# Attention in a hybrid layer: values' products in two halves over three buffers of exponentials, statistics moved, the split of keys and queries moved to GpSimd

### What is the reference?

```python
x = x + rotate_and_quantise(layernorm(x))      # a first mixing layer
x = x + experts(layernorm(x))                  # 8 experts, top 2: square(relu(h @ w1)) @ w2
q, k, v = heads(layernorm(x))                  # 16 heads of 8
x = x + (softmax(q @ k.T / sqrt(8)) @ v) @ Wo.T + bo
x = x + experts(layernorm(x))
```

### What does the change do?

1. `PB` gets a third buffer. A step's values' product is made in two halves of 256 queries, one in the next step behind two score fills and one in the step after that; `first_pass` and the scores change places.
2. The low part of keys and queries was a second ScalarE operation on the bank, with a bias and a mask as scale. Now GpSimd multiplies the copied keys or queries by the mask, and adds as before.
3. Mean and inverse deviation of the attention's layer norm are computed by VectorE beside the first expert layers, a block late, and kept in `mv2` and `rs2`; before, this was done in the last expert block and within the attention steps.
4. The places of three side tasks move: one "out" task, the copy of `acc`, and the normalising of rows for the next sequence.

The core of the diff:

```diff
-        PB = sb("PB", [P, 2, HG, BLK])
+        PB = sb("PB", [P, 3, HG, BLK])
...
-    if kk == (3 if g else 1):
+    if kk == 3:
         return "out", 2 * G - 1
...
# GpSimd, split_out
+                mask = nmq if task % 2 else nmk
+                pl.tensor_tensor(tr[:, task % 2, :], qf[:, task % 2, :], mask.broadcast_to([P, BLK]), ALU.mult
+                                 ).then_inc(G_("high_masked"), 1)
+                pl.wait_ge(G_("high_masked"), 4 * G + task + 1)
                 pl.tensor_tensor(dst, qf[:, task % 2, :], tr[:, task % 2, :].bitcast(F32), ALU.add
                                  ).then_inc(G_("qk_split"), 1)
...
# ScalarE, proj_out and the steps
-                act.activation(qf[:, q, :], bank, ACT.Identity, bias=bias, scale=DH ** -0.5 if q else 1.0)
-                act.activation(tr[:, q, :], bank, ACT.Identity, bias=low_bias, scale=low_scale
+                act.activation(qf[:, q, :], bank, ACT.Identity, bias=bias, scale=DH ** -0.5 if q else 1.0
                                ).then_inc(G_("act_taken" if G else "qkp_taken"), 1)
...
-                    if j == 0 and s >= 2:
-                        act.wait_ge(G_("pv_done"), s - 1)
-                    act.activation(PB[:, s % 2, j, :], scores, ACT.Exp).then_inc(G_("act_taken"), 1)
-                    if j == 2 and s % 8 == 0 and s:
+                    if j == 0 and s >= 3:
+                        act.wait_ge(G_("pv_done"), s - 2)
+                    act.activation(PB[:, s % 3, j, :], scores, ACT.Exp).then_inc(G_("act_taken"), 1)
+                    if j == 2 and s % 8 == 1 and s > 1:
                         acc_out(s // 8 - 1)
...
# VectorE: expert blocks, attention_start, the steps
+                    if f == 0 and n and e == 6:
+                        attention_stats(n - 1)
+                    if f == 0 and n and e == 7:
+                        attention_rsqrt(n - 1)
...
-                    layer_norm(2, 0)
-                elif e == 2:
-                    ln_stats(1)
+                    ln_norm(2, 0)
                 elif e == 3:
-                    ln_rsqrt()
                     ln_norm(2, 1)
...
-                if 0 <= G < GROUPS - NG and g < 2:
-                    if kk == 8:
-                        ln_stats(2 * b + 2 + g)
-                    if kk == 10:
-                        ln_rsqrt()
-                    if kk == 12:
-                        ln_norm(2, 2 * b + 2 + g)
+                if 0 <= G < GROUPS - NG and g < 2 and kk == 6:
+                    ln_norm(2, 2 * b + 2 + g)
+                if G == 3 and kk == 8:
+                    attention_stats(NBLK - 1)
+                if G == 3 and kk == 10:
+                    attention_rsqrt(NBLK - 1)
...
# TensorE, times_values(s, half) and the steps
+                n = slice(half * BLK // 2, (half + 1) * BLK // 2)
                 for j in range(HG):
-                    ins = pe.matmul(acc[RB * j:RB * (j + 1), :], Vg[:, G % 2, t, j, :], PB[:, s % 2, j, :],
-                                    start=(t == 0), stop=(t == TPB - 1))
-                ins.then_inc(G_("pv_done"), 1)
+                    ins = pe.matmul(acc[RB * j:RB * (j + 1), n], Vg[:, G % 2, t, j, :], PB[:, s % 3, j, n],
+                                    start=(t == 0 and half == 0), stop=(t == TPB - 1), skip_group_check=True)
+                if half:
+                    ins.then_inc(G_("pv_done"), 1)
...
             for s in range(STEP0, STEP1):
-                if s > 0:
-                    times_values(s - 1)
                 fill_for_act(s)
+                if s > 1:
+                    times_values(s - 2, 1)
                 if s >= 0:
                     scores(s, 3)
+                if s + 1 < STEP1 - STEPS:
+                    first_pass(s + 1, 0)
                 if 0 <= s + 1 < STEP1:
                     scores(s + 1, 0)
-                if s + 1 < STEP1 - STEPS:
-                    first_pass(s + 1, 0)
+                if s > 0:
+                    times_values(s - 1, 0)
                 fill_for_max(s + 1)
                 if 0 <= s + 1 < STEP1:
                     scores(s + 1, 1)
-                    scores(s + 1, 2)
                 if s + 1 < STEP1 - STEPS:
                     first_pass(s + 1, 1)
-            times_values(STEP1 - 1)
+                if 0 <= s + 1 < STEP1:
+                    scores(s + 1, 2)
+            times_values(STEP1 - 2, 1)
+            times_values(STEP1 - 1, 0)
+            times_values(STEP1 - 1, 1)
```

More of the change, by code:

```diff
@@ L49, in __init__ @@
     def __init__(self, eng, sem):
-        self.eng, self.sem, self.n, self.base = eng, sem, 0, 0
+        self.eng, self.sem, self.n = eng, sem, 0
     def __call__(self, ins):
@@ L54, in __call__ @@
         ins.then_inc(self.sem, 1)
[L55 to L67, removed]
+        self.eng.wait_ge(self.sem, self.n)
 GROUPS = B * NG
@@ L158, in hybrid_layer @@
         tr = sb("tr", [P, 2, BLK], F32R)
-        mbias = sb("mbias", [P, 2 * NG + 1])
         wqh = sb("wqh", [P, NG, P], F32R)
@@ L204, in hybrid_layer @@
         rs = sb("rs", [P, LNA * TPK])
+        mv2 = sb("mv2", [P, NBLK * TPK, 2])
+        rs2 = sb("rs2", [P, NBLK * TPK])
         nt = sb("nt", [P, LNA * TPK])
@@ L282, in hybrid_layer @@
             "act_filled", "act_taken", "max_filled", "max_taken", "pv_done", "acc_stored",
-            "qkp_done", "qkp_taken", "qk_split", "mx_ready", "qs_ready",
+            "qkp_done", "qkp_taken", "qk_split", "high_masked", "mx_ready", "qs_ready",
             "ot_done", "o_normed", "obt_done", "obt_stored", "wo_done", "x_added", "x_biased",
@@ L552, in attention_start @@
                     act.wait_ge(G_("qs_ready"), 1)
[L553 to L557, removed]
                 elif e in (1, 5):
@@ L575, in proj_out @@
                 bias = bqs[:, g:g + 1] if q else bqk[:, NG + g:NG + g + 1]
-                low_bias = mbias[:, g:g + 1] if q else mbias[:, NG + g:NG + g + 1]
-                low_scale = mbias[:, 2 * NG:2 * NG + 1] if q else nmk
                 if G == 0:
@@ L662, in ln_rsqrt, with attention_stats, attention_rsqrt, ln_apply @@
                 rsqrt(ve[:, 0:tiles], rs[:, 0:tiles], nt[:, 0:tiles])
-            def ln_apply(n, dst, k):
+            def attention_stats(n):
+                tiles = slice(TPK * n, TPK * (n + 1))
+                for i in range(TPK):
+                    ins = dve.bn_stats(st[:, i, :], x[:, ds(n * BLK + i * D, D)])
+                link(ins)
+                dve.memset(pad[:], 0.0)
+                for i in range(TPK):
+                    ins = dve.bn_aggr(mv2[:, TPK * n + i, :], st[:, i, :])
+                link(ins)
+                link(dve.tensor_scalar(ve[:, 0:TPK], mv2[:, tiles, 1], LN_EPS, None, ALU.add))
+            def attention_rsqrt(n):
+                rsqrt(ve[:, 0:TPK], rs2[:, TPK * n:TPK * (n + 1)], nt[:, 0:TPK])
+            def ln_apply(n, dst, k, mean=mv, scale=rs):
                 for i in range(TPK):
                     c = k * TPK + i
-                    ins = dve.tensor_scalar(dst[:, i, :], x[:, ds(n * BLK + i * D, D)], mv[:, c, 0:1],
-                                            rs[:, c:c + 1], ALU.subtract, ALU.mult)
+                    ins = dve.tensor_scalar(dst[:, i, :], x[:, ds(n * BLK + i * D, D)], mean[:, c, 0:1],
+                                            scale[:, c:c + 1], ALU.subtract, ALU.mult)
                 ins.then_inc(G_("h_ready"), 1)
@@ L676, in ln_norm @@
                     dve.wait_ge(*h_turned(kind - 1, NBLK - 1))
-                ln_apply(n, hb, 0)
+                if kind == 2:
+                    ln_apply(n, hb, n, mv2, rs2)
+                else:
+                    ln_apply(n, hb, 0)
             def layer_norm(kind, n):
@@ L1246, in first_pass, with times_values @@
                 ins.then_inc(G_("max_filled"), 1)
-            def times_values(s):
+            def times_values(s, half):
                 G, kk = divmod(s, STEPS)
                 t = kk % TPB
[L1252 to L1256, removed]
+                if half == 0:
+                    pe.wait_ge(*act_taken("exp", s, HG - 1))
+                    if kk == 0:
+                        pe.wait_ge(G_("vg_ready"), G + 1)
+                    if t == 0 and s:
+                        pe.wait_ge(G_("acc_stored"), s // 8)
+                n = slice(half * BLK // 2, (half + 1) * BLK // 2)
                 for j in range(HG):
-                    ins = pe.matmul(acc[RB * j:RB * (j + 1), :], Vg[:, G % 2, t, j, :], PB[:, s % 2, j, :],
-                                    start=(t == 0), stop=(t == TPB - 1))
-                ins.then_inc(G_("pv_done"), 1)
+                    ins = pe.matmul(acc[RB * j:RB * (j + 1), n], Vg[:, G % 2, t, j, :], PB[:, s % 3, j, n],
+                                    start=(t == 0 and half == 0), stop=(t == TPB - 1), skip_group_check=True)
+                if half:
+                    ins.then_inc(G_("pv_done"), 1)
             def fill_for_act(s):
```

### What does the profiler show before the change?

One profiled execution on the slowest core, in us unless ns is written; L12 is line 12 of the kernel. 1 busy time (PEld: TensorE's weight loads), 2 busy tenths in 40 slices (PEclk: granted clock), 3 DMA queues, 4 the chain that ended last, 5 costly groups with the idle time before them and its releaser, 6 DMA issues.

```text
span 1543.7 us, 21738 instructions
## 1 busy us (share of the span) xinstructions
PE 1344.5 (87%) x7955; PEld 733.1 (47%) x7955; DVE 1110.5 (72%) x2581; ACT 925.4 (60%) x1749; POOL 156.2 (10%) x136
## 2 busy tenths in 40 slices
PE   2879999888888889888888888888888888999999
PEld 1568988753222323332223332223332222789898
DVE  7587878778678676686685777876876870578786
ACT  1146666542566676665676767676766676565655
POOL 1022000030111100101101011101001000000000
PEclk8789999985687897886887989997988896899999
DMA  4100000000000000000000000000000000000000
GB/s 162 30 1 1 1 1 1 1 1 1 0 1 1 1 0 1 0 1 0 1 0 1 1 1 0 1 1 1 0 1 1 1 1 1 1 15 8 15 8 15
DMA packets 6120, 10.83 MB, mean 7 GB/s; under 512 B 1907, under 2 KB 3574, under 8 KB 5878
## 3 DMA queue, kind: packets, MB, share of 16 engines
q1 hardware_dynamic: 6014, 9.45, 1.8%
HBM read 7.28 MB, written 2.10 MB: 6 GB/s over the span
## 4 chain that ended last, share of the span: by engine, by line
PE 74%; DVE 12%; ACT 11%; issue 2%; DMA 0%; SPq 0%; ACTq 0%; DVEq 0%
PE acc L1258 20%; PE six L1091 14%; PE six L1231 10%; DVE mxp L919 7%; PE six L1080 6%; PE six L1082 5%; PE six L1081 5%; PE misc L1231 5%; ACT PB L630 4%; ACT tr L584 3%; PE six L1244 3%; ACT SC L583 2%; PE misc L1080 1%; DVE rs L649 1%; PE six L1197 1%
## 5 line engine op out<-in xcount | busy, mean ns | idle before, releaser
L919 DVE TENSOR_REDUCE mxp<-six 128x2 f32<-128x1024 f32 x512 | 616.4, 1223 | 237.0 <-PE six L1244 232.9
L630 ACT ACTIVATE PB<-six 128x512 f32<-128x512 f32 x682 | 383.4, 602 | 149.6 <-PE six L1231 89.7
L1231 PE MATMUL six<-Q,K 32*128 32x512 f32 x682 | 299.3, 550 | 77.2 <-ACT tr L584 38.0
L1258 PE MATMUL acc<-PB,Vg 128*32 128x512 f32 x2048 | 330.2, 722 | 0.7 <-ACT PB L630 0.7
L1244 PE MATMUL six<-K,Q 32*128 32x512 f32 x1024 | 291.3, 569 | 25.3 <-DVE mxp L919 23.5
L1231 PEld LDWEIGHTS six<-Q,K 32*128 32x128 f32 x682 | 114.1, 206 | 299.5 <-ACT PB L630 171.3
L1091 PEld LDWEIGHTS six<-w2s,PB 128*128 128x128 f32 x2048 | 246.9, 192 | 9.6
L1091 PE MATMUL six<-w2s,PB 128*128 128x128 f32 x2048 | 250.7, 276 | 0.0
L630 ACT ACTIVATE PB<-misc 128x512 f32<-128x512 f32 x342 | 206.1, 603 | 55.7 <-PE six L1231 46.7
L523 ACT ACTIVATE PB<-six 128x512 f32<-128x512 f32 x256 | 151.5, 599 | 145.5 <-PE six L1082 125.6
L1231 PE MATMUL misc<-Q,K 32*128 32x512 f32 x342 | 186.2, 545 | 36.5 <-ACT tr L584 17.4
(11 more groups left out here) (232 smaller groups left out, 1148.2 us busy)
## 6 DMA issues: line engine op xcount, KB each, us to landing
x<-in_x SPq DMA_DIRECT2D x4, 512.0 KB, 5.7
SC<-in_w_om SPq DMA_DIRECT2D x1, 2048.0 KB, 14.3
out<-x SPq DMA_DIRECT2D x8, 256.0 KB, 2.0
VH<-in_w SPq DMA_DIRECT2D x1, 1024.0 KB, 9.4
Vg<-in_wqs SPq DMA_DIRECT2D x1, 256.0 KB, 7.2
Vg<-in_wks SPq DMA_DIRECT2D x1, 256.0 KB, 6.1
cst<-in_cst SPq DMA_DIRECT2D x1, 81.5 KB, 3.1
nwb<-in_nw SPq DMA_DIRECT2D x1, 64.0 KB
```

Of the source, the lines that this page charges most:

```text
L630: act.activation(PB[:, s % 2, j, :], scores, ACT.Exp).then_inc(G_("act_taken"), 1)
L919: dve.reduce_max(dst, taken_slot("max", s, i).rearrange("p (a n) -> p a n", a=2), AX.X).then_inc(G_("max_taken"), 1)
L1231: pe.matmul(bank, K[rows, G % NG, t * P:(t + 1) * P], Q[rows, G % NG, u * BLK:(u + 1) * BLK], start=True, stop=True).then_inc(G_("act_fill ...
L1258: ins = pe.matmul(acc[RB * j:RB * (j + 1), :], Vg[:, G % 2, t, j, :], PB[:, s % 2, j, :], start=(t == 0), stop=(t == TPB - 1))
```

### How long did it take before?

| | us |
|---|---|
| median of 3 runs (lowest, highest) | 1551.6 (1544.62, 1563.46) |
| profiled execution: its own time | 1545.49 |
| its span | 1543.7 |
| busy: PE, DVE, ACT, POOL | 1344.5, 1110.5, 925.4, 156.2 |

### What was expected?

The prediction took an ordered loop through TensorE's values product and the exponentials to bound attention, then VectorE. 1552 - 65 (plain steps) - 40 (projection steps) - 5 (statistics) gave about 1442 us, range 1375 to 1510.

### Faster or slower?

Run time went down by 14.7%.

The changed kernel takes 1325.17 us (median of four runs, 1321.59 to 1329.44) against 1555.11 us before: a ratio of 0.8525, 95% interval 0.8465 to 0.8586. The prediction said 1442 us, with a range of 1375 to 1510 us.

What follows compares the result with a forecast made beforehand.

Steps and rivals of the forecast that it cites:

- plain step: Attention step without projection, 3.31 us: about 0.5 us off each of some 200, 100 us, 65 us after remaining stalls.
- Projection steps: Attention steps with a key or query projection, 4.38 us at full clock: 56 give 0.75 us each, about 40 us.
- What bounds a step after: In plain attention steps VectorE becomes the bound: two maxima, 2.45 us, and 2.7 to 2.8 us with side work.
- The product in halves: Values' product leaves attention's ordered loop: one half a step late ahead of the scores, the other behind two score fills.
- the feared way: In attention, doubled values' matmuls at near whole fixed cost add up to 1.06 us, 256 times: about 1590 us; slower 0.05.
- GpSimd's second operation: In projection steps GpSimd has time for about 1.3 us more, while ScalarE loses its second pass of 0.77 us.
- Statistics: Moved beside the first experts: about 4 us a block out of attention and last expert block, 5 us net at most.

### Why was the prediction wrong?

The main cause of the measured outcome is the rework of the values' product: alone, on the kernel before, it gave a ratio of 0.8625, where the whole change gives 0.8525. Four steps of nearly every group also project keys or queries for a later group; they are called projection steps here. The change works by two routes of about equal size. Steps became shorter at the full clock (112 us of the 218 us that attention lost), and TensorE's granted clock, at 2.4 GHz otherwise, all but stopped falling to its lower level of 1.2 GHz within attention (320 us at that level before, 49 us after; the other 106 us). The rework alone shows both: 102 us came by shorter steps, and 92 us as the time at the lower level went from 320 to 41 us.

- **No term for the clock.** This is the step that failed. The prediction priced plain and projection steps by rows at the full clock ("4.38 us at the full clock") and subtracted that from a time of which a third of attention ran at half clock. The profile before showed it: its clock line, and a mean granted clock of 0.89 from 800 to 1300 us; over the whole of attention it was 0.83. The term is worth 106 us, and 1442 - 106 = 1336 us lies within 1% of the 1325 us measured. That TensorE's waits bring the clock down was shown directly: with four products by zero added to each projection step, just where TensorE waited, the kernel before became faster, 1503 us against 1570 us, with 59 us more work, the same step lengths at the full clock, and 166 us instead of 320 us at the low clock.
- **The size of the steps, twice off in opposite directions.** The prediction took 3.31 us as a plain step and gave each 0.5 us, 100 us in all, then kept 65 us. That row was misread: its step also had a side task, four matmuls that transpose. At the full clock, steps without projections averaged 2.96 us, those with such a transposition 3.3 us, and many without any side task ran at 2.62 us. The last kind came down by about 0.45 us, to 2.17 us, near the 0.5 us assumed, but those with a transposition only to about 3.1 us; the mean loss is 0.21 us, some 40 us in all. Projection steps were taken at 0.75 us each, 40 us; they lost 1.24 us each, 69 us; the rework of the values' product alone takes 0.93 us from them, GpSimd's multiplication alone 0.66 us. The sum, 112 us with the last group, is that of the prediction (110 us), by luck.
- **What bounds a step after.** The prediction held that VectorE would bound a plain step, at 2.7 to 2.8 us. The number came (2.75 us on average), the reason only in part. VectorE's idle time before the maxima did fall from 237.0 to 52.6 us, and it was busy for 640 of the 733 us of attention. But TensorE was busy for 707 us, waited 18.4 us in all for VectorE's maxima, and VectorE waited 48.3 us for TensorE. Of the chain of work that ended last in attention, values' products hold 27.2%, the scores for the exponentials 22.5% and the maxima 20.1%. And a step without side tasks took 2.17 us, less than two maxima of 1.22 us.
- **The product in halves.** Right that it leaves the loop, and right that the feared way did not come. At the full clock the scores start 0.57 us after a half and 0.99 us after a whole product, so halving costs 2 x 0.57 - 0.99 = 0.15 us a step, and not 1.06 us. (The prediction's price for that way does not come out of its own numbers: 256 x 1.06 = 271 us, on top of 1442, is 1713 us and not 1590 us.) The busy times, 336.4 us for the halves and 330.2 us for the wholes, lie at different mean clocks, 0.97 and 0.83. The halving itself is needed: with a whole product at the late place the time was 0.8879 of before, and steps without projections were not shorter than before.
- **GpSimd's second operation.** Right: it has the time. Put on the kernel before alone, the move brought projection steps down by 0.66 us, near the 0.77 us of the pass that it removes. But that kernel came to 0.9291 of before, more than those 37 us: again the clock, 170 us at the low level instead of 320 us. On top of the values' rework little is left of it (0.8625 to 0.8525 of before, together with the statistics; projection steps 3.45 to 3.14 us), since that had already filled the same waits.
- **Statistics.** Predicted at 5 us at most, not run alone; between 60 and 300 us of the span VectorE was busy 201.2 us instead of 183.0 us and TensorE 226.9 instead of 223.9 us, and the first exponential of attention came no later (362.1 us, 365.6 us before), so no cost beside the first experts can be seen.

### What carries over to other kernels?

Before durations are summed, look at the granted clock of the stretch: if it is below full, find which waits of TensorE come before its falls, and count what the change does to those waits as a term of its own. Filling such waits paid here even with useless work, and so did taking them away by less work on another engine; but two cures for the same falls did not add. And price a step by the mean over the stretch, not by one row of the timeline; see first what else stands in that row's step.

### What did the runs show of the hardware that was not expected?

The clock fell 29 times within attention while TensorE was busy for 819.50 of 950.53 us, and 24 of these falls came behind waits for ScalarE's second pass, 56 waits of about 1 us each (longest 1.1 us) in four steps in a row. It fell 7 times with the same steps when work stood in those waits. The Trainium skill, "TensorE: Matmul & The Clock Gate", section "A second HAM failure mode: psum-queue depth-cycling", tells of a kernel in which frequent short idling between groups of matmuls makes the clock go back and forth between its two levels; these traces agree, with 29 falls before and 3 after.

It takes no row of waits, though. Each of the three falls of the changed kernel came within 1 us of the end of a single wait of 1.3 us for VectorE's maxima, with no other wait of TensorE in the two steps before.

A microsecond less at the low level was worth about 0.3 us in three kernels (44 us for 154, 45 us for 150, 92 us for 279) and 0.4 us in the changed one (106 us for 271), not the 0.5 us that TensorE's half speed alone would make. The other engines kept their pace meanwhile: a maximum took 1223 ns on average before and 1217 ns after, an exponential 602 and 598 ns. At the low level a projection step of the kernel before took 6.24 us (1064.55 to 1070.79 us of its trace) instead of 4.38 us.

The kernel before varies with its clock, too: in the execution of 1545.49 us the mean granted clock was 0.867, in one of 1554.52 us 0.858, and in six others of 1561.75 to 1574.61 us between 0.843 and 0.853.
